# Routing and scatter of seven of eight token blocks moved into the attention stage ahead of each expert stage

### What is the reference?

```python
# gelu expert layer, twice (x normalised by a layer norm before it)
router_probs = softmax(einsum('bsd,de->bse', x, gate_w) + gate_b)
expert_values, expert_indices = top_k(router_probs, k=2)
expert_values = expert_values / (sum(expert_values) + 1e-09)
all_outputs = einsum('bsei,eid->bsed', gelu(einsum('bsd,edi->bsei', x, ew1) + eb1), ew2) + eb2
weights_E = (one_hot(expert_indices) * expert_values[..., None]).sum(axis=2)
return x + _mlp(x, sh_w1, sh_b1, sh_w2, sh_b2) + einsum('bse,bsed->bsd', weights_E, all_outputs)

# attention + swiglu expert layer, twice
X = X + ctx @ wo
h2 = rmsnorm(X, norm2_w).reshape(B * S, d)
topw, topi = top_k(softmax(h2 @ router_w), k=2)
topw = softmax(topw)
shared = swiglu(h2, sh_gate, sh_up, sh_down)
eout = einsum('etf,efd->etd', silu(h2 @ e_gate) * (h2 @ e_up), e_down)
return X + shared + (eout weighted by topw and summed over the chosen experts)

# order
x = x + diff_attention(ln(x));  x = x + gelu_experts(ln(x))
x = x + causal_attention(ln(x)); x = x + gelu_experts(ln(x))
x = x + single_head(ln(x));      x = x + swiglu_layer(ln(x))
x = x + recurrence(ln(x));       x = x + swiglu_layer(ln(x))
```

### Which lines change?

A Router holds the routing of one block in steps. Each attention stage, from its second pair of sequences on, runs these steps for the block that the pair before it finished: norm, transposes, logits, choice and prefix are placed in slots 6 to 14 of the second sequence of a pair, and GpSimd sends two rows' transfers in each group of the pair after that. The first pair is taken out of the hardware loop and written out. The expert stage routes only the last block, computes the gate weights and the tile table at its start, and then goes through the shared expert of all eight blocks, with its own transposes of the normalised rows. The buffer isn't cleared; instead eight more indirect transfers put a row of zeros at the 128 places behind each list. The add of the shared expert's second bias moves from the end of a gelu stage to each block.

```diff
+class Router:
...
+    def norm(self, dve, n, b):
+        src = self.blocks(self.SRC)
+        dve.wait_ge(self.copy_ready, n + 1)
+        mean, rs = [self.G[k][:, :].rearrange("p (b t) -> p b t", t=TPB) for k in ("mean", "rs")]
+        for t in range(TPB):
+            if self.gelu:
+                last = dve.tensor_scalar(self.xn[:, t, :], src[:, b + 1, t, :], mean[:, b + 1, t:t + 1], rs[:, b + 1, t:t + 1], ALU.subtract, ALU.mult)
+            else:
+                last = dve.tensor_scalar(self.xn[:, t, :], src[:, b + 1, t, :], rs[:, b + 1, t:t + 1], None, ALU.mult)
+        last.then_inc(self.xn_ready, 1)
+
+    def copied(self, act, n, b):
+        act.wait_ge(self.xn_ready, n + 1)
+        xs0, xs1 = [self.blocks(a) for a in self.G["xs"]]
+        act.activation(xs0[:, b, :, 0:D], self.xn[:, :, :], ACT.Identity)
+        act.activation(xs1[:, b, :, 0:D], self.xn[:, :, :], ACT.Identity).then_inc(self.copy_ready, 1)
+
+    def turn(self, pe, n, b, bank):
+        pe.wait_ge(self.xn_ready, n + 1)
+        for t in range(TPB):
+            last = pe.transpose(bank[:, t * P:(t + 1) * P], self.xn[:, t, :], self.G["ident"][:, :])
+        last.then_inc(self.xT_psum, 1)
+
+    def turned(self, act, n, bank):
+        act.wait_ge(self.xT_psum, n + 1)
+        act.activation(self.xT[:, :], bank[:, :], ACT.Identity, scale=1.0 if self.gelu else self.K["nw"][:, :]).then_inc(self.xT_ready, 1)
+
+    def logits(self, pe, n, bank, full):
+        pe.wait_ge(self.xT_ready, n + 1)
+        for t in range(TPB):
+            last = pe.matmul(bank[:, t * E:(t + 1) * E], self.xT[:, t * P:(t + 1) * P], self.K["gw"][:, :], start=True, stop=True)
+        last.then_inc(full, 1)
...
+    def choose_first(self, dve, n, b, bank, full, count, read=None):
+        ch = Chain(dve, self.route_step, n * 16)
+        lp = bank[:, 0:TPB * E].rearrange("p (t e) -> p t e", e=E)
+        l2 = self.blocks(self.G["l2"])
+        dve.wait_ge(full, count)
+        if self.gelu:
+            ch(dve.tensor_tensor(self.lg[:, :, :], lp, self.per_expert(self.K["gb"][:, :]), ALU.add))
+        else:
+            ch(dve.tensor_copy(self.lg[:, :, :], lp))
+        ch(dve.reduce_max(self.r1[:, :], self.lg[:, :, :], AX))
+        if read:
+            dve.wait_ge(read, count - 1)
+        last = dve.tensor_tensor(l2[:, b, :, :], self.lg[:, :, :], self.per_tile(self.r1[:, :]), ALU.subtract)
+        if read:
+            last.then_inc(read, 1)
+        ch(dve.tensor_tensor(self.cc[:, :, :], self.lg[:, :, :], self.per_tile(self.r1[:, :]), ALU.is_equal))
+
+    def choose_second(self, dve, n):
+        ch = Chain(dve, self.route_step, n * 16 + 3)
+        ch(dve.tensor_tensor(self.o1[:, :, :], self.cc[:, :, :], self.per_expert(self.G["C"]["rank"][:, :]), ALU.mult))
+        ch(dve.reduce_max(self.r2[:, :], self.o1[:, :, :], AX))
+        ch(dve.tensor_tensor(self.oh[:, 0, :, :], self.o1[:, :, :], self.per_tile(self.r2[:, :]), ALU.is_equal))
+        ch(dve.scalar_tensor_tensor(self.o2[:, :, :], self.oh[:, 0, :, :], -3e38, self.lg[:, :, :], ALU.mult, ALU.add))
+
+    def choose_third(self, dve, n, b):
+        ch = Chain(dve, self.route_step, n * 16 + 7)
+        d2 = self.G["d2"][:, :].rearrange("p (b t) -> p b t", t=TPB)
+        ch(dve.reduce_max(self.r3[:, :], self.o2[:, :, :], AX))
+        dve.tensor_tensor(d2[:, b, :], self.r3[:, :], self.r1[:, :], ALU.subtract)
+        ch(dve.tensor_tensor(self.cc[:, :, :], self.o2[:, :, :], self.per_tile(self.r3[:, :]), ALU.is_equal))
+        ch(dve.tensor_tensor(self.o1[:, :, :], self.cc[:, :, :], self.per_expert(self.G["C"]["rank"][:, :]), ALU.mult))
+
+    def choose_fourth(self, dve, n):
+        ch = Chain(dve, self.route_step, n * 16 + 10)
+        ch(dve.reduce_max(self.r2[:, :], self.o1[:, :, :], AX))
+        ch(dve.tensor_tensor(self.oh[:, 1, :, :], self.o1[:, :, :], self.per_tile(self.r2[:, :]), ALU.is_equal))
+        dve.tensor_tensor(self.Mb[:, :, :], self.oh[:, 0, :, :], self.oh[:, 1, :, :], ALU.add).then_inc(self.m_ready, 1)
+        dve.wait_ge(self.m_ready, n + 1)
+        ch(dve.reduce_sum(self.Msum[:, :], self.Mb[:, :, :].rearrange("p t e -> p e t"), AX))
+
+    def prefix(self, pe, n, bank, full):
+        C = self.G["C"]
+        pos = bank[:, 0:TPB * E].rearrange("p (t e) -> p t e", e=E)
+        pe.wait_ge(self.m_ready, n + 1)
+        pe.matmul(pos, C["before"][:, :], self.Mb[:, :, :], start=True, stop=False)
+        for t in range(TPB - 1):
+            pe.matmul(pos[:, t + 1:TPB, :], C["ones"][:, :], self.Mb[:, t:t + 1, :].to_broadcast([P, TPB - 1 - t, E]), start=False, stop=False, skip_group_check=True)
+        pe.matmul(pos, C["ones"][:, :], self.G["Mrun"][:, :].unsqueeze(1).to_broadcast([P, TPB, E]), start=False, stop=True).then_inc(full, 1)
+
+    def place(self, dve, n, b, bank, full, count, read=None):
+        ch = Chain(dve, self.route_step, n * 16 + 13)
+        pos, Mrun = bank[:, 0:TPB * E].rearrange("p (t e) -> p t e", e=E), self.G["Mrun"]
+        dve.wait_ge(full, count)
+        ch(dve.tensor_tensor(self.qv[:, :, :], pos, self.per_expert(self.G["C"]["ebase"][:, :]), ALU.add))
+        ch(dve.tensor_tensor(self.prod[:, :, :, :], self.oh[:, :, :, :], self.qv[:, :, :].unsqueeze(1).to_broadcast([P, 2, TPB, E]), ALU.mult))
+        if read:
+            dve.wait_ge(read, count - 1)
+        last = dve.tensor_tensor(Mrun[:, :], Mrun[:, :], self.Msum[:, :], ALU.add)
+        if read:
+            last.then_inc(read, 1)
+        ch(dve.reduce_sum(self.dstf[:, :, :], self.prod[:, :, :, :], AX))
+        dve.tensor_copy(self.G["dst"][:, b, :], self.dstf[:, :, :].rearrange("p c t -> p (c t)")).then_inc(self.dst_ready, 1)
+
+    def send(self, pool, n, b, k):
+        pool.wait_ge(self.dst_ready, n + 1)
+        pool.wait_ge(self.copy_ready, n + 2)
+        c, t = k // TPB, k % TPB
+        pool.indirect_dma_start(
+            out=self.G["XBUF"][:, :], out_offset=bass.IndirectOffsetOnAxis(ap=self.G["dst"][:, b, k:k + 1], axis=0),
+            in_=self.G["xs"][c][:, b * TPB + t, :], in_offset=None).then_inc(self.sent, 16)
...
             sp.wait_ge(tab_ready, 1)
-            sp.wait_ge(sent, 16 * 2 * NTT)
+            sp.wait_ge(sent, 16 * (2 * NTT + E))
...
-            def dispatch(b):
-                pool.wait_ge(dst_ready, b + 1)
-                pool.wait_ge(xn_ready, b + 1)
-                pool.wait_ge(copy_ready, b + 1)
-                for t in range(TPB):
-                    for c in range(2):
-                        pool.indirect_dma_start(
-                            out=XBUF[:, :], out_offset=bass.IndirectOffsetOnAxis(ap=dst[:, b, c * TPB + t:c * TPB + t + 1], axis=0),
-                            in_=xs[c][:, b * TPB + t, :], in_offset=None).then_inc(sent, 16)
-
-            for b in range(NBLK):
-                dispatch(b)
+            for k in range(2 * TPB):
+                route.send(pool, 0, NBLK - 1, k)
+            pool.wait_ge(pads_ready, 1)
+            for e in range(E):
+                pool.indirect_dma_start(
+                    out=XBUF[:, :], out_offset=bass.IndirectOffsetOnAxis(ap=padi[:, e:e + 1], axis=0),
+                    in_=G["zrow"][:, :], in_offset=None, bounds_check=E * CAP - 1, oob_is_err=False).then_inc(sent, 16)
...
+            route.turned(act, 0, misc)
+            route.copied(act, 0, NBLK - 1)
+            turned(0)
+            act.wait_ge(route.route_step, 16)
+            act.activation(l2[:, :, :], l2[:, :, :], ACT.Exp)
+            act.activation(e2[:, :], d2[:, :], ACT.Exp).then_inc(ex_ready, 1)
+            if not gelu:
+                act.wait_ge(fx_ready, 1)
+                act.activation(e2[:, :], d2[:, :], ACT.Exp).then_inc(ex_ready, 1)
+            turned(1)
+            for n in range(NBLK):
+                shared(n)
+                if n + 2 < NBLK:
+                    turned(n + 2)
...
+            route.start(dve)
+            route.norm(dve, 0, NBLK - 1)
+            route.choose_first(dve, 0, NBLK - 1, misc, lg_psum, 1)
+            route.choose_second(dve, 0)
+            route.choose_third(dve, 0, NBLK - 1)
+            route.choose_fourth(dve, 0)
+            route.place(dve, 0, NBLK - 1, posb, pos_psum, 1)
+            dve.memset(spare[:, :], 0.0).then_inc(route.route_step, 1)
+
+            ch = Chain(dve, w_step, 0)
+            dve.wait_ge(ex_ready, 1)
+            ch(dve.reduce_sum(S[:, :], l2[:, :, :], AX))
...
+            if not gelu:
+                shared_hidden(0)
...
+            pads = Chain(dve, pad_step, 0)
+            pads(dve.tensor_scalar(padf[0][:, :], nE[:, :], C["slot"][:, 0:1], None, ALU.add))
+            pads(dve.tensor_scalar(padf[1][:, :], padf[0][:, :], float(CAP), 1e6, ALU.is_ge, ALU.mult))
+            pads(dve.tensor_tensor(padf[2][:, :], padf[0][:, :], C["ebase"][:, :], ALU.add))
+            pads(dve.tensor_tensor(padf[3][:, :], padf[2][:, :], padf[1][:, :], ALU.add))
+            dve.tensor_copy(padi[:, :], padf[3][:, :]).then_inc(pads_ready, 1)
+            if gelu:
```

(133 more changed lines are left out.)

346 lines of the change are left out of this document (129 added, 217 removed).

### What did one profiled run look like?

How to read it: one execution, slowest core, us unless ns; L and a number is a source line. 1 busy time by engine, 2 the same in 40 slices (tenths; PEclk the granted TensorE clock), 3 DMA queues, 4 the chain that set the end, 5 groups by cost and what they waited for, 6 DMA issues and landing times. The chain is left out here.

```text
span 3126.5 us, 72238 instructions
## 1 busy us (share of the span) xinstructions
PE 2592.1 (83%) x20250; PEld 2121.4 (68%) x20250; DVE 2212.8 (71%) x6122; ACT 1576.6 (50%) x3604; POOL 1104.4 (35%) x2174
## 2 busy tenths in 40 slices
PE   0999999779769999889569999779466689997794
PEld 0788887559758887689457777569123467776594
DVE  2788888654578887544678888566667688887565
ACT  0555555337536665357337777224145257774142
POOL 2222322275421221655123333556301323333753
PEclk9999999899979999899779999789777889998897
DMA  7111111212301110322201111223200011112124
GB/s 278 42 34 34 37 34 37 80 54 67 104 22 24 27 27 20 104 60 72 61 10 28 27 26 24 74 61 84 59 6 0 9 25 24 27 27 60 54 79 119
DMA packets 163899, 159.45 MB, mean 51 GB/s; under 512 B 31559, under 2 KB 128341, under 8 KB 161680
## 3 DMA queue, kind: packets, MB, share of 16 engines
q1 hardware_dynamic: 144144, 104.94, 13.5%
q0 software_dynamic: 17280, 34.65, 3.4%
q10 hardware_dynamic: 2304, 17.83, 1.3%
HBM read 58.22 MB, written 56.36 MB: 37 GB/s over the span
## 5 line engine op out<-in xcount | busy, mean ns | idle before, releaser
L1194 DVE TENSOR_REDUCE A_mx<-A_s 128x2 f32<-128x512 f32 x1056 | 714.8, 685 | 156.1 <-PE A_s L1377 148.8
L1027 ACT ACTIVATE A_Pm<-A_t 128x384 f32<-128x384 f32 (+1 forms) x1024 | 557.3, 544 | 239.8 <-PE A_t L1393 216.6
L1377 PE MATMUL A_s<-A_KB,A_Q 128*128 128x128 f32 (+1 forms) x2112 | 503.2, 321 | 7.2 <-DVE A_mx L1194 3.0
L1393 PE MATMUL A_t<-A_Q,A_KB 128*128 128x256 f32 (+1 forms) x2048 | 423.6, 288 | 0.0
L236 POOL DMA_INDIRECT ybuf<-F_yo,F_idx x284 | 297.2, 1046 | 248.8 <-DVE F_yo L454 132.8
L964 POOL TENSOR_TENSOR A_mh<-A_mx,A_nil 128x8 fp32r<-128x8 f32 x260 | 58.1, 223 | 913.3 <-DVE A_mx L1194 910.4
L1377 PEld LDWEIGHTS A_s<-A_KB,A_Q 128*128 128x128 f32 x2112 | 329.2, 196 | 46.7 <-DVE A_mx L1194 29.8
L1393 PEld LDWEIGHTS A_t<-A_Q,A_KB 128*128 128x128 f32 x2048 | 318.9, 193 | 0.4 <-issue 0.4
L589 PE MATMUL F_hb<-F_xT,F_wt 128*128 128x128 f32 x2272 | 310.0, 280 | 1.4 <-ACT F_xT L281 0.5
L226 POOL DMA_INDIRECT xbuf<-xs,F_dst x256 | 250.7, 979 | 143.2 <-issue 75.9
L1405 PE MATMUL A_ot<-A_Pm,A_V 128*32 128x256 f32 (+3 forms) x3640 | 293.1, 386 | 1.9 <-ACT A_O L1041 1.9
(11 more groups left out here) (385 smaller groups left out, 5848.7 us busy)
## 6 DMA issues: line engine op xcount, KB each, us to landing
A_KB<-A_kst SPq DMA_DIRECT2D x408, 64.0 KB
F_xr<-xbuf SPq DMA_DIRECT2D x284, 68.0 KB
xbuf<-zero ACTq DMA_DIRECT2D x16, 1088.0 KB, 18.3
A_KB<-A_kst SPq DMA_DIRECT2D x136, 128.0 KB
xs<-ybuf SPq DMA_DIRECT2D x32, 512.0 KB, 6.9
ybuf<-F_yo,F_idx POOLq DMA_INDIRECT x284
F_WA<-in_L_ffn_ew SPq DMA_DIRECT2D x2, 2048.0 KB, 8.3
F_WA<-in_L_ffn_ew SPq DMA_DIRECT2D x16, 256.0 KB, 5.4
```

The lines of the kernel that those rows point to most:

```text
L1027: act.activation(Pm[r][:, j, :], tbank[j % 2][:, 0:PW], ACT.Exp, scale=SCALE).then_inc(t_free, 1)
L1194: dve.reduce_max(mx[r][:, :, j], sbank[use_ % SB][:, :].rearrange("p (t k) -> p t k", t=TPS), AX).then_inc(s_free, 1)
L1377: last = pe.matmul(o[:, t * SEQ:t * SEQ + nk], Q1[q][:, c0 + t * P:c0 + (t + 1) * P], KB[q][:, j % HPT, c0:c0 + nk], start=not masked, sto ...
L1393: last = pe.matmul(o[:, t * SEQ:(t + 1) * SEQ - q0], KB[q][:, j % HPT, c0 + t * P:c0 + (t + 1) * P], Q2[g % 2][:, c2 + q0:c2 + SEQ], start ...
```

### What were the times without the change?

| | before |
|---|---|
| time, median of 3 | 3130.82 us |
| profiled execution, time / span | 3128.17 / 3126.5 us |
| TensorE (PE) busy | 2592.1 us, 83% |
| VectorE (DVE) busy | 2212.8 us, 71% |
| ScalarE (ACT) busy | 1576.6 us, 50% |
| GpSimd (POOL) busy | 1104.4 us, 35% |
| 100 to 580 us (A1): PE / DVE / ACT busy of 480 us | 473.6 / 398.4 / 283.0 us |
| 2864 to 2970 us (F4, routing and shared expert): PE / DVE / ACT busy of 106 us | 76.0 / 59.7 / 20.5 us |
| the same stretch: granted TensorE clock | 0.76 of full speed |

### Did it help?

The kernel now needs 6.0% more time.

The changed kernel takes 3317.86 us (median of 8 runs, 3315.47 to 3321.86), the kernel before beside it 3130.31 us (8 runs, 3126.74 to 3133.05): 1.0603 times as long, 95% interval 1.0591 to 1.0614. The forecast was 3120 us, between 3072 and 3168 us. The profiled execution of the changed kernel took 3324.93 us, 7 us more than the median, so differences of its stages sum to somewhat more than the difference of the medians.

What follows compares the result with a forecast made beforehand. The prediction took TensorE to bound the kernel where the change acts, with VectorE behind it. Its terms, -29 - 60 + 76 + 5 = -8 us, led from 3131 to 3123 us; it forecast 3120 us, between 3072 and 3168 us.

Steps and rivals of the forecast that it cites:

- Start: -29 us forecast: Initialisation and first attention stage: without the row buffer's clearing transfers, first weights come near 35 us instead of 64.2, 29 us gained.
- Attention: +76 us: Attention stages: second transposes, logits, prefix and some 25 VectorE instructions per block add 2.7 us per block, 76 us.
- +5 us for transfers: Ends of the attention stages: scatters of rows add 5 us.
- 2.7 us per block: Attention: VectorE, 84 to 88% busy, passes TensorE for a while; 1.7 us TensorE and 5 us VectorE work cost this.
- The rival that I had named: Attention: VectorE has no slack, all 5 us per block show, 140 us instead of 76, near 3185 us; slower overall 0.37.
- 1.7 us of TensorE: Attention, per block: second set of four transposes, logits and prefix on TensorE; 48 us for TensorE alone.
- Expert stages: -60 us forecast: Expert stages: routing leaves seven of eight blocks; less a longer serial start, 18 us per swiglu and 12 per gelu stage saved.
- a cycle of 8.5 us in the swiglu stages and 2 us less per block in the gelu stages: Expert stages: block cycle after logits, prefix and chained choice leave seven of eight blocks; a swiglu-type block cost 10.5 us before.

### Why was the prediction wrong?

The forecast was 3120 us (four terms that sum to -8 us, 3123 us); measured were 3318 us, 188 us slower. Two terms failed, and both ran the wrong way.

**The main cause.** Moving the routing made the four attention stages 216 us longer (7.7 us for each of the 28 blocks moved), and the expert stages gave nothing back for it: they became 14 us longer. The start gained 35 us. Neither part alone explains the outcome. With the order of one TensorE step put right the kernel took 3222.4 us instead of 3317.9, the expert stages then 91 us shorter than before, and it was still 92 us slower than before, because of attention.

**Start: -29 us forecast, -35 us measured.** The step was right: without the clearing transfers TensorE's first product comes 35.2 us earlier, and no later stage takes it back.

**Attention: +76 us and +5 us for transfers forecast, +216 us measured.** This step failed: "VectorE, 84 to 88% busy, passes TensorE there for a while, so I take 2.7 us per block". I let VectorE's free 12 to 16% carry 4 of its 5 us per block. It can't: VectorE's spare time lies between instructions that TensorE needs at fixed points, the maxima of every group of scores among them, and work put between them delays those. Three runs bear on it. With 13 small VectorE instructions (2.9 us per block) added that nothing waits for, the kernel took 64 us more: 2.1 us per block in the traces, 2.3 by the medians. With the chain of choice and placing taken out of attention, and TensorE's wait for it too (in a kernel that also had the transfers out and the turn mended), the attention stages became 67 us shorter: 2.4 us per block, for 3.6 us of VectorE's busy time. With two steps of the chain one slot earlier in three of the stages, TensorE's wait for its result (11.5 us in A5) went, a wait for the ordinary maxima (12.4 us) came, and these stages were 8 us shorter in all, within what stages that were not touched also varied by. The rival that I had named, all 5 us showing, 140 us in sum and 3185 us in the end, had VectorE's missing slack right, but not its size: two thirds to four fifths of VectorE's time showed. Its 3185 us are too low because it kept my terms for the transfers, for TensorE's share and for the expert stages.

The transfers were the second thing missed, in size: 54 us, not 5. With the 56 transfers of each stage issued in the expert stage instead, the kernel took 3275.8 us, 42 us less. I had priced only those at the stages' ends, and too low: 30 us lie there, since eight transfers hold back GpSimd's last norms and add and the barrier behind them takes 5.6 us instead of 1. The other 24 us lie among the pairs, 21 of them in the two stages in which GpSimd also does an add of 256 elements per partition. The transfers push this add beside VectorE's small instructions: one of 32 elements took 0.65 us instead of 0.19 there, and 0.19 us where only a transfer stood beside it; six pairs took 291.8 us instead of 281.0.

With both out, 94 us are left, 3.3 us per block. I had taken 1.7 us of TensorE for this; TensorE was busy for 2.1 us more per block and idle for 1.3 us more. The idle part is waits at the hand-overs (1.1 us for the router's norm in each block, 7.7 us in A5), and part of the busy time is a slower clock (0.97 over 243 us of A5 with both out, 1.00 before). How the 94 us divide further was only argued from the waits, not measured by runs.

**Expert stages: -60 us forecast, +14 us measured.** The step that failed was "I estimate a cycle of 8.5 us in the swiglu stages and 2 us less per block in the gelu stages". What was removed was VectorE's and GpSimd's work and some of TensorE's, and I took it that the cycle would fall to TensorE's. But the new loop turns block n+1 where ScalarE's program has that copy ahead of block n's activation. ScalarE sat idle for 10.7 us of a cycle until TensorE had made all of the hidden products and the turn, TensorE then waited 3.1 us for the gelu, and its next product ran at 0.54 of full clock, 6.7 us instead of 3.8. The cycle of F1 went from 10.1 us to 13.6 us. With the turn two blocks ahead it was 8.1 us, the 2 us less that I had forecast, and 6.9 us in the swiglu stages, where I had forecast 8.5. The four stages were then 104 us shorter than in the changed kernel and 91 us shorter than before. The edit stood in the diff: `turn(b + 2)` had become `turn(n + 1)`, and I read past it.

**The sum that the runs give**, in differences of the stages: -35 (start) + 54 (transfers in attention) + 67 (choice in attention) + 95 (the rest of the routing in attention) - 91 (expert stages with the turn in order) + 104 (the turn out of order) + 2 (other stages) = +196 us, against 3323.2 - 3126.5 = 196.7 us of span in the two profiled executions (187.6 us between the medians). The 54 were taken from a pair of kernels that differ in the transfers alone, the 67 from a pair that differ in the choice and the wait for it, and the 95 is what is left of the 216. The parts don't add freely, though: with the transfers back in the expert stage and the turn in order, the expert stage was bound by GpSimd's 72 transfers at 1.26 us each, and the kernel took 3241.3 us, 19 us more than with the turn alone.

### What carries over to other kernels?

Before work is moved onto an engine that is 85% busy beside the one that bounds the stage, ask at which points the bounding engine waits for it; if these come every few microseconds, take the moved instructions at most of their length (here 2.1 to 2.3 us of 2.9, and 2.4 of 3.6), and moving them to another slot mostly renames the wait. When a loop is rewritten, write down the order of each shared step in every engine's program: one step that comes a block later for its producer than for its consumer's queue cost 95 us here, and it showed only in the idle time and releaser of the engine between. What is taken off the engines beside the critical one gives nothing until the critical chain itself is seen to be shorter. And before a slower instruction is put down to what stands beside it, look for a stage in which only one of the two neighbours is there.

### What did the runs show of the hardware?

- An indirect transfer of 128 rows kept GpSimd for 0.96 us, 1.26 us from start to start, in the attention and in the expert stages alike; 72 of them are about 91 us, more than eight blocks of the shared expert take.
- VectorE's instructions of 32 elements from two tiles in SBUF took 0.19 us by themselves and 0.19 us inside such a transfer (twelve of twelve in A2), and 0.65 us beside GpSimd's add of 256 elements per partition; that add began 0.14 us earlier and ended 0.06 us earlier. One that stood beside the end of a transfer and the first 0.1 us of the add took 0.40 us.
- From GpSimd's last add to the next stage's first issue it took 5.6 us where eight indirect transfers had been issued less than 15 us before, and 1 us where none had. What of the barrier waits there was not tried.
- Behind TensorE's pause of 3.09 us in F1 the next product had a granted clock of 0.54 and took 6.68 us; behind one of 0.43 us it had 1.00 and took 3.81 us. The pause alone doesn't settle it: in the run with the choice one slot earlier, a product of F2 behind the same 3.09 us had 1.00 and took 3.81 us.
